# Masks ahead of the root of the norms, integer weights converted on ScalarE, and new orders on every engine

**Profile.** One profiled execution on the slowest core, in us unless ns is written; L12 is line 12 of the kernel. 1 busy time (PEld: TensorE's weight loads), 2 busy tenths in 40 slices (PEclk: granted clock), 3 DMA queues, 4 the chain that ended last, 5 costly groups with the idle time before them and its releaser, 6 DMA issues.

```text
span 105.9 us, 2276 instructions; the slowest of 8 cores (103.1 to 105.9 us)
## 1 busy us (share of the span) xinstructions
PE 93.1 (88%) x717; PEld 61.4 (58%) x717; DVE 73.6 (70%) x280; ACT 49.8 (47%) x118; POOL 47.5 (45%) x101
## 2 busy tenths in 40 slices
PE   4879999969994929999998999979998999999960
PEld 1236867536450303544443646968867998999950
DVE  4626706999996843799997794397356788976571
ACT  2306241248872016899492797527697300133300
POOL 6940299861099887799635000080223002034231
PEclk9999999999999985999999999999999999999999
DMA  1920045622110102100300000000000000000001
GB/s 10 214 97 0 24 104 111 242 60 54 50 40 2 49 6 52 49 3 2 75 0 6 0 3 6 0 0 0 0 0 0 6 0 0 0 0 6 25 28 50
DMA packets 3763, 3.63 MB, mean 34 GB/s; under 512 B 952, under 2 KB 3176, under 8 KB 3752
## 3 DMA queue, kind: packets, MB, share of 16 engines
q1 hardware_dynamic: 3032, 1.99, 7.5%
q10 hardware_dynamic: 592, 1.38, 5.1%
q0 software_dynamic: 128, 0.13, 0.6%
HBM read 1.64 MB, written 0.26 MB: 18 GB/s over the span
## 4 chain that ended last, share of the span: by engine, by line
PE 61%; DVE 15%; POOL 10%; DMA 4%; ACT 3%; issue 3%; POOLq 1%; SPq 0%; ACTq 0%
DVE summed L716 9%; PE bank_s L1169 6%; PE bank_s L959 6%; PE bank_ctx L977 5%; DMA wq<-wq_in 4%; PE bank_s L1130 4%; POOL scales L503 4%; POOL nrm L499 4%; PE bank_s L939 3%; PE bank_s L1179 3%; DVE neg_max L727 2%; PE bank_s L853 2%; PE bank_misc L1010 2%; PE bank_s L1086 2%; PE bank_s L860 2%
## 5 line engine op out<-in xcount | busy, mean ns | idle before, releaser
L716 DVE CUSTOM_DVE_ANT_0 summed<-bank_s,fence 128x384 bf16<-128x384 f32 (+2 forms) x64 | 27.4, 485 | 8.4 <-PE bank_s L939 8.4
L529 POOL TENSOR_TENSOR rstd<-mv,minus_half 128x1 f32<-128x1 f32 x16 | 8.7, 549 | 37.7 <-DVE mv L795 37.5
L613 ACT ACTIVATE probs<-bank_s 128x512 f32<-128x512 f32 x40 | 21.1, 604 | 8.8 <-PE bank_s L959 8.6
L959 PE MATMUL bank_s<-qk_all 128*128 128x384 bf16 (+2 forms) x64 | 14.1, 317 | 0.0
L977 PE MATMUL bank_ctx<-probs,v_aug 128*9 128x512 f32 (+3 forms) x128 | 10.8, 443 | 3.6 <-POOL probs L520 3.6
L939 PE MATMUL bank_s<-qk_all 128*128 128x384 bf16 (+2 forms) x64 | 13.4, 309 | 0.1
L959 PEld LDWEIGHTS bank_s<-qk_all 128*128 128x128 bf16 x64 | 5.6, 103 | 6.7 <-issue 3.4
L798 DVE TENSOR_SCALAR xn<-bank_s,mv,rstd 128x128 f32<-128x128 f32 x16 | 6.5, 409 | 3.8 <-POOL rstd L529 3.6
L520 POOL TENSOR_SCALAR_AFFINE_SELECT probs<-probs 128x512 f32<-128x512 f32 x12 | 7.3, 629 | 2.8 <-ACT probs L613 2.7
L939 PEld LDWEIGHTS bank_s<-qk_all 128*128 128x128 bf16 x64 | 5.2, 100 | 5.7 <-DVE row_max L716 2.4
L1169 PE MATMUL bank_s<-h_sb,pw 128*128 128x128 f32 x42 | 7.9, 298 | 0.0
(11 more groups left out here) (176 smaller groups left out, 191.4 us busy)
## 6 DMA issues: line engine op xcount, KB each, us to landing
qk_all<-parts SPq DMA_DIRECT2D x40, 32.0 KB
wi<-wi_in ACTq DMA_DIRECT2D x1, 576.0 KB, 4.9
wabc<-wabc_in ACTq DMA_DIRECT2D x1, 384.0 KB, 5.7
xT<-xT_in ACTq DMA_DIRECT2D x1, 256.0 KB, 3.4
out<-xn SPq DMA_DIRECT2D x4, 64.0 KB, 1.6
qk_all<-parts ACTq DMA_DIRECT2D x4, 32.0 KB
qk_all<-parts POOLq DMA_DIRECT2D x4, 32.0 KB, 2.4
w<-w_in SPq DMA_DIRECT2D x1, 80.0 KB, 5.4
```

What stands on the lines that cost most here:

```text
L529: nc.gpsimd.tensor_tensor(rstd[:, stage, i:i + 1], mv[:, stage, i, 1:2], minus_half[:, :], ALU.pow)._wait_ge(s_aggr[stage], i + 1).then_in ...
L613: nc.scalar.activation(dst, src, ACT.Exp, scale=SCALE)._wait_ge(s_s2, k + 1).then_inc(s_exp, 1)
L716: last = v.tensor_tensor_reduce(out=parts_of_tile(summed, k, tile)[b][3], in0=scores, in1=fence[:, SEQ - cols:SEQ], scale=1.0, scalar=MASK ...
L959: last = mm(dst, keys_of(n, h)[:, j * P:(j + 1) * P], queries_of(n, h)[:, j * P:SEQ], start=True, stop=not in_psum)
```

**Old kernel.**

| what | value |
|---|---|
| time, median of 3 runs | 107.64 us (107.63 to 107.72) |
| profiled execution | time 107.55 us, span 105.9 us |
| spans of the eight cores | 103.1 to 105.9 us |
| busy TensorE, VectorE, ScalarE, GpSimd | 93.1, 73.6, 49.8, 47.5 us |
| chain that ended last, by engine | PE 61%, DVE 15%, POOL 10%, DMA 4%, ACT 3% |
| GpSimd conversions of integer weights | 9, at 44.99 to 51.97 us, 0.53 + 3.48 + 0.52 us |
| ScalarE `scale_w` x4 | at 50.21 us, 1.28 us |
| TensorE `ctx_back` x4 | at 67.12 us, 0.60 us |

**Computes.**

```python
x = _layernorm(x + attn(x))          # 16 heads of 8, low-rank keys and values, causal softmax, 512 positions
x = _layernorm(x + low_rank_mlp(x))  # 128 -> 32 -> 512, gelu, 512 -> 32 -> 128
x = _layernorm(x + recurrence(x))    # h = h @ A.T + x_t @ B.T, y = h @ C.T; A, B, C divided by their sigma
x = _layernorm(x + gated_mlp(x))     # integer weights / 127; silu(gate) * up, 384 wide
```

```python
v = W.T @ u; v = v / (norm(v) + 1e-12)
u = W @ v;   u = u / (norm(u) + 1e-12)
...
sigma = u @ (W @ v)
```

**Patch.** On GpSimd `mask(0, 0)` and `mask(0, 1)` come ahead of `roots`, the other masks are spread among the scales, and the nine conversions go. ScalarE converts the weights in three instructions of three chunks each; TensorE's waits on them count to 3 instead of 9. `spectral(7)` and what follows from it on ScalarE come behind the last `exp` and the last `pv`. The lists of all engines, and with them the order in which the uses of one PSUM bank follow each other (`MISC`), are new. Beside the lists nothing else changes.

```diff
-LAST_MASKS = [(0, 0), (3, 0), (1, 0), (2, 0), (0, 1), (1, 1), (3, 1)]
+LAST_MASKS = [(0, 0), (1, 0), (3, 0), (2, 0), (0, 1), (1, 1), (3, 1)]
@@ GpSimd
-            def dequant(c):
-                nc.gpsimd.tensor_scalar(wf[:, c, :], wi[:, c, :], DEQUANT, None, ALU.mult)._wait_ge(s_wi, 16).then_inc(s_wf, 1)
-            even_products(); odd_products(); roots(); mask(0, 0); scale(0); scale(1); mask(0, 1); scale(2); scale(3)
-            scale(4); scale(5); scale(6); scale(7); scale(8); scale(9); scale(10); mask(0, 3); mask(0, 2); scale(11)
-            scale(12); scale(13); scale(14); scale(15); scale(16); scale(17); scale(18); scale(19); scale(20)
-            sigma(0); sigma(1); sigma(2); dequant(0); mask(1, 0); dequant(1); dequant(2); dequant(3); dequant(4)
-            dequant(5); dequant(6); dequant(7); mask(1, 1); mask(1, 3); mask(1, 2); dequant(8); mask(2, 0); mask(2, 1)
-            mask(2, 3); mask(2, 2); root(0, 0); root(0, 1); root(0, 2); root(0, 3); root(1, 0); root(1, 1); root(1, 2)
...
+            even_products(); odd_products(); mask(0, 0); mask(0, 1); roots(); scale(0); scale(1); mask(0, 3)
+            mask(0, 2); scale(2); scale(3); scale(4); mask(1, 0); scale(5); scale(6); mask(1, 1); scale(7); scale(8)
+            mask(1, 3); mask(1, 2); scale(9); scale(10); scale(11); scale(12); scale(13); scale(14); scale(15)
+            scale(16); mask(2, 0); scale(17); mask(2, 1); scale(18); mask(2, 3); mask(2, 2); scale(19); scale(20)
+            sigma(0); sigma(1); sigma(2); root(0, 0); root(0, 1); root(0, 2); root(0, 3); root(1, 0); root(1, 1)
...
@@ ScalarE
+            def dequant(c):
+                three = slice(HC * c, HC * c + HC)
+                nc.scalar.activation(wf[:, three, :], wi[:, three, :], ACT.Copy, scale=DEQUANT)._wait_ge(s_wi, 16).then_inc(s_wf, 1)
-            exp(21); copy_half(2, 1); exp(22); exp(23); exp(24); copy_spectral(7); scale_w(0); scale_w(1); scale_w(2)
-            scale_w(3); exp(25); exp(26); exp(27); exp(28); exp(29); exp(30); exp(31); exp(32); exp(33); exp(34)
-            exp(35); exp(36); exp(37); exp(38); exp(39); gelu_table(); copy_power(0); copy_power(1); copy_ctx_back(0)
...
+            exp(38); exp(39); gelu_table(); copy_spectral(7); scale_w(0); scale_w(1); scale_w(2); scale_w(3)
+            copy_power(0); copy_ctx_back(0); copy_ctx_back(1); copy_power(1); copy_power(2); copy_power(3)
...
@@ TensorE
-            s1(11); s1(12); s2(4); max_t(0, 1); s1(13); warm_ctx(5); s1(14); s2(5); warm_ctx(6); spectral(6); s2(6)
-            s1(15); s2(7); s2(8); s1(16); s1(17); s2(9); s1(18); warm_ctx(7); s1(19); warm_ctx(8); warm_ctx(9)
-            warm_ctx(10); max_t(1, 0); pv(0, 0); s1(20); s1(21); pv(0, 1); s1(22); s1(23); s1(24); max_t(1, 1)
-            pv(0, 3); s2(10); s1(25); s2(11); s2(12); s1(26); s2(13); pv(0, 2); s2(14); max_t(2, 0); s1(27); s1(28)
...
-            warm_scores(5); s2(38); ctx_t(2); s2(39); pv(3, 0); pv(3, 1); pv(3, 3); pv(3, 2); power(0); residual(0, 0)
-            residual(0, 1); residual(0, 2); residual(0, 3); last_ctx_t(0); last_ctx_t(1); power(1); ctx_back(0)
...
+            max_t(0, 1); s1(16); warm_ctx(9); warm_ctx(10); s1(17); s2(5); s2(6); s2(7); max_t(1, 0); s2(8); s1(18)
+            s2(9); s1(19); spectral(6); s1(20); s1(21); pv(0, 0); max_t(1, 1); s1(22); s1(23); s2(10); s2(11); s1(24)
+            pv(0, 1); s1(25); s1(26); s2(12); s2(13); s2(14); s1(27); s2(15); max_t(2, 0); s1(28); s2(16); s2(17)
+            s1(29); pv(0, 3); pv(0, 2); s2(18); s2(19); s1(30); s1(31); s1(32); max_t(2, 1); s2(20); s1(33); s2(21)
...
+            pv(3, 3); pv(3, 2); ctx_t(2); warm_scores(2); warm_scores(3); warm_scores(4); warm_scores(5); spectral(7)
+            residual(0, 2); residual(0, 3); last_ctx_t(0); last_ctx_t(1); power(0); ctx_back(0); ctx_back(1); power(1)
...
```

More of the change, by code:

```diff
@@ L88 @@
 MISC = [("spectral", 1), ("spectral", 2), ("spectral", 3), ("spectral", 4), ("max_t", 0, 0), ("spectral", 5),
-        ("max_t", 0, 1), ("spectral", 6), ("max_t", 1, 0), ("max_t", 1, 1), ("max_t", 2, 0), ("ctx_t", 0),
-        ("max_t", 2, 1), ("spectral", 7), ("max_t", 3, 0), ("max_t", 3, 1), ("ctx_t", 1), ("ctx_t", 2),
+        ("max_t", 0, 1), ("max_t", 1, 0), ("spectral", 6), ("max_t", 1, 1), ("max_t", 2, 0), ("max_t", 2, 1),
+        ("max_t", 3, 0), ("ctx_t", 0), ("max_t", 3, 1), ("ctx_t", 1), ("ctx_t", 2), ("spectral", 7),
         ("power", 0), ("power", 1), ("power", 2), ("power", 3), ("power", 4), ("power", 5), ("power", 6),
@@ L530, in root @@
                                         ALU.pow)._wait_ge(s_aggr[stage], i + 1).then_inc(s_root[stage], 1)
-            even_products(); odd_products(); roots(); mask(0, 0); scale(0); scale(1); mask(0, 1); scale(2); scale(3)
-            scale(4); scale(5); scale(6); scale(7); scale(8); scale(9); scale(10); mask(0, 3); mask(0, 2); scale(11)
-            scale(12); scale(13); scale(14); scale(15); scale(16); scale(17); scale(18); scale(19); scale(20)
-            sigma(0); sigma(1); sigma(2); dequant(0); mask(1, 0); dequant(1); dequant(2); dequant(3); dequant(4)
-            dequant(5); dequant(6); dequant(7); mask(1, 1); mask(1, 3); mask(1, 2); dequant(8); mask(2, 0); mask(2, 1)
-            mask(2, 3); mask(2, 2); root(0, 0); root(0, 1); root(0, 2); root(0, 3); root(1, 0); root(1, 1); root(1, 2)
-            root(1, 3); root(2, 0); root(2, 1); root(2, 2); root(2, 3); root(3, 0); root(3, 1); root(3, 2); root(3, 3)
+            even_products(); odd_products(); mask(0, 0); mask(0, 1); roots(); scale(0); scale(1); mask(0, 3)
[3 more added lines that the diff above has]
+            sigma(0); sigma(1); sigma(2); root(0, 0); root(0, 1); root(0, 2); root(0, 3); root(1, 0); root(1, 1)
+            root(1, 2); root(1, 3); root(2, 0); root(2, 1); root(2, 2); root(2, 3); root(3, 0); root(3, 1); root(3, 2)
+            root(3, 3)
         @block.scalar
@@ L669, in silu @@
                 nc.scalar.activation(sil[:, i, :, :], gate, ACT.Silu)._wait_ge(s_gate, i + 1).then_inc(s_sil, 1)
[L670 to L673, removed]
@@ L674, in _ @@
-            exp(21); copy_half(2, 1); exp(22); exp(23); exp(24); copy_spectral(7); scale_w(0); scale_w(1); scale_w(2)
-            scale_w(3); exp(25); exp(26); exp(27); exp(28); exp(29); exp(30); exp(31); exp(32); exp(33); exp(34)
-            exp(35); exp(36); exp(37); exp(38); exp(39); gelu_table(); copy_power(0); copy_power(1); copy_ctx_back(0)
-            copy_ctx_back(1); copy_power(2); copy_power(3); copy_power(4); gelu(0); gelu(1); copy_low(0); gelu(2)
-            copy_low(1); gelu(3); copy_t(1, 0); copy_low(2); silu_table(); copy_low(3); copy_t(1, 1); copy_input(0)
@@ L679, in _ @@
-            copy_power(5); copy_input(1); copy_power(6); copy_t(1, 2); copy_power(7); copy_input(2); copy_t(1, 3)
-            copy_input(3); copy_t(2, 0); silu(0); copy_t(2, 1); copy_t(2, 2); silu(1); copy_t(2, 3); silu(2); silu(3)
+            copy_w1(); place(0); place(1); load_wi(); copy_spectral(3); copy_m4(); copy_spectral(4); dequant(0)
+            copy_max(0, 0); copy_max(0, 1); exp(0); exp(1); exp(2); exp(3); exp(4); dequant(1); copy_spectral(5)
+            dequant(2); copy_max(0, 2); copy_max(0, 3); exp(5); exp(6); copy_half(1, 0); exp(7); exp(8); exp(9)
@@ new lines, in _ @@
+            copy_spectral(6); copy_half(1, 1); exp(10); exp(11); exp(12); exp(13); exp(14); copy_half(2, 0); exp(15)
+            exp(16); exp(17); exp(18); exp(19); copy_half(2, 1); exp(20); exp(21); exp(22); exp(23); exp(24); exp(25)
+            exp(26); exp(27); exp(28); exp(29); exp(30); exp(31); exp(32); exp(33); exp(34); exp(35); exp(36); exp(37)
+            exp(38); exp(39); gelu_table(); copy_spectral(7); scale_w(0); scale_w(1); scale_w(2); scale_w(3)
+            copy_power(0); copy_ctx_back(0); copy_ctx_back(1); copy_power(1); copy_power(2); copy_power(3)
@@ L682, in _ @@
+            copy_power(4); gelu(0); gelu(1); copy_low(0); gelu(2); copy_low(1); gelu(3); copy_low(2); copy_power(5)
+            copy_t(1, 0); silu_table(); copy_low(3); copy_input(0); copy_power(6); copy_t(1, 1); copy_t(1, 2)
+            copy_input(1); copy_power(7); copy_input(2); copy_t(1, 3); copy_input(3); copy_t(2, 0); copy_t(2, 1)
+            silu(0); silu(1); copy_t(2, 2); silu(2); copy_t(2, 3); silu(3)
         @block.vector
@@ L821, in product @@
                 v.tensor_tensor(hid2[:, i, :, :], up, sil[:, i, :, :], ALU.mult)._wait_ge(s_up, i + 1).then_inc(s_hid2, 1)
[L822 to L835, removed]
@@ L836, in _ @@
-            aggr(1, 0); norm(1, 0); moments(1, 1); aggr(1, 1); norm(1, 1); moments(1, 2); aggr(1, 2); norm(1, 2)
[L837 to L844, removed]
+            reduce(0); reduce(1); reduce(2); reduce(3); reduce(4); reduce(5); negate(0, 0); negate_low(0, 0)
@@ new lines, in _ @@
+            reduce(6); reduce(7); reduce(8); reduce(9); reduce(10); negate(0, 1); reduce(11); reduce(12)
+            negate_low(0, 1); reduce(13); reduce(14); reduce(15); negate(1, 0); negate_low(1, 0); reduce(16)
```

(74 more changed lines are left out.)

**Outcome.** Change in run time: -3.4%.

| | before | after |
|---|---|---|
| time, median | 107.63 us (4 runs, 107.40 to 107.72) | 103.78 us (4 runs, 103.34 to 104.84) |
| ratio | 1 | 0.966, 95% interval 0.958 to 0.974 |
| profiled span of the slowest core | 105.9 us | 102.3 us |
| spans of the eight cores | 103.1 to 105.9 us | 99.8 to 102.3 us |

The account below looks back on a forecast made before the run. Between 29 and 65 us a chain through GpSimd was taken to hold the kernel, TensorE and VectorE close behind. Sum: 107.6 - 3.8 + 1.2 = 105.0 us, 8 in 10 within 103.0 to 107.0.

Parts of the forecast that it names:

- Both idle times of TensorE go, 3.6 us: TensorE ahead of the first and third pv: idle 1.40 and 2.23 us, both to vanish as masks come earlier.
- The lower clock's cost goes too, 1.3 us: Stretch after 29 to 40 us, granted clock 0.90: about 1.3 us of its cost (0.1 of 13 us) should go.
- VectorE becomes the limit, so 3.8 of 4.9 us stay: Attention stage: VectorE, busy 7.59 us of 11 and 10.72 of 13, takes over as limit; 3.8 of 4.9 us kept.
- 1.2 us is given back behind the last pv: Before the transposes back: four warm matmuls, context transpose, last spectral step, its copy and four scalings cost 1.2 us.
- Conversions are off the path on GpSimd and free on ScalarE: Nine conversions leave GpSimd, off the path there; three of about 0.5 us on ScalarE fall mostly into idle time.
- The new orders of the last 40 us are neutral: Last 40 us of the kernel: the new orders were taken as neutral, adding nothing to the sum.
- The strongest way to the other side: Late quad 0 exponentials delay masks and root, postponed spectral step holds power chain and recurrence: 108.6 us; slower 0.14.

**Why the prediction was right, and where it was wrong.**

Forecast were 105.0 us and a range of 103.0 to 107.0; measured were 103.78 us.

**The main cause of the measured 3.85 us** is that TensorE no longer waits on GpSimd's masks (3.6 to 4.0 us on every core before, nothing after), since these no longer stand behind the root, the scales and the conversions, and since the other engines' new orders leave it work until the masks are there. TensorE's waits on one core before and one after whose first s1 starts alike, at 14.6 and 14.7 us (window 24 to 66 and 24 to 70 us; each row: who, for whom, us in total, times, longest):

```profile
PE bank_ctx L977 <- POOL probs L520: 3.9, 3, 2.2
PE bank_misc L1010 <- DVE neg_max L731: 1.0, 2, 0.6
PE bank_s L959 <- DMA qk_all<-max_rows: 1.0, 1, 1.0
```

```profile
PE bank_s L961 <- DMA qk_all<-max_rows: 1.5, 1, 1.5
PE bank_misc L1117 <- ACT pw L541: 0.2, 1, 0.2
PE bank_misc L1117 <- ACT wn L577: 0.2, 1, 0.2
```

In the attention stage 5.9 us of waits became 1.5 (the two of 0.2 us lie behind it). With the root alone moved back ahead of the masks the kernel took 109.17 us, 5.4 more, and the whole gain was gone. That is the price under the new orders, in which the root's operands are ready 15.1 us behind the first score on the slowest core, and not 12.5 us as before. The gain needs three parts together: with the first quad's masks alone moved ahead in the kernel before, the next quad's pv waited 3.75 us (0.74 and 3.01) and the kernel took 108.16 us (one run); with GpSimd's masks of quads 0 and 1 among the scales but the spectral step in its old place TensorE waited 2.9 to 4.9 us for sigma and the kernel took 111.87 us; with GpSimd's whole order and the spectral step postponed but TensorE's, ScalarE's and VectorE's orders otherwise old, it took 107.18 us. In that last kernel the three cores at the full clock were some 2 us faster than before, from the first s1 to the end, and the five at a lower clock hid it. How the last 3.4 us divide between TensorE's order, ScalarE's and VectorE's was not tried, nor were their new orders with GpSimd's old list.

- **Both idle times of TensorE go, 3.6 us**: right in size. The margin was misjudged: the third pv was to be reached near 41.5 us and the last masks to end near 38.6, 2.9 us ahead; the pv came at 39.41, 0.6 us behind the mask that it needs (38.77), and the last mask ended at 39.36.
- **The lower clock's cost goes too, 1.3 us**: wrong. The two cores of the kernel before that had the lower clock (0.92 from 28 to 50 us) took 31.7 and 31.6 us from first to last pv, the six at the full clock 31.9. The slower matmuls only filled time in which the others waited, for the maxima (0.8 to 1.3 us) and the next masks (up to 0.4). Where TensorE had less to wait for, the lower clock did cost: with GpSimd's order and the late spectral step alone, 1.6 us between two cores with nearly the same waits (32.11 and 30.50 us).
- **VectorE becomes the limit, so 3.8 of 4.9 us stay**: wrong in size, and half right in mechanism. From 29 to 40 us VectorE and TensorE are both full (10.69 and 10.89 of 11 us). The new wait is another one, SyncE's issue queue, 1.5 us. The stage up to the last pv became 5.1 us shorter from its first pv, and 5.3 us from the first score on those two cores. Part of this is work that left the stage (see the next point): 1.3 us, and up to 0.9 us more for the four idle matmuls. Like for like 3.1 to 4.0 us were gained. That the forecast 3.8 lies in there is partly luck: it counted 1.3 us of clock that was no cost and took off 1.1 us for VectorE, and the two nearly cancel.
- **1.2 us is given back behind the last pv**: the mechanism is right and the size was 1.7. The step that failed is the account: the context transpose, the four idle matmuls and the spectral step were charged behind the last pv and not credited ahead of it, where they no longer stood. With the transpose and the spectral step put back ahead, the stage behind the pv was 1.4 us shorter, the stage ahead of it 1.6 us longer (1.3 us by the two items, 0.3 us by a wait that came before them), and the time was 103.46 us, the same within what was measured. The uncredited 1.3 us are enough for what the sum missed: -3.8 + 1.2 = -2.6 us was forecast, and -5.3 + 1.7 = -3.6 us measured on those two cores (spans 103.2 and 99.8 us).
- **Conversions are off the path on GpSimd and free on ScalarE**: right, nearly. With them back on GpSimd behind sigma the kernel took 103.70 us. In their old place in the kernel before, ahead of the masks of quad 1, a pv of that quad waited up to 0.4 us on four cores. And with seven of them and all 21 scales ahead of the masks of quad 1, and the root delayed, a pv waited 3.01 us.
- **The new orders of the last 40 us are neutral**: not contradicted. Without the transpose and the spectral step the part behind the last pv took 41.0 us against 40.7 before, and the four idle matmuls are in the 41.0; the orders alone were not tried.
- **The strongest way to the other side** (late exponentials hold the early masks, these hold the root, and the power chain waits for the postponed spectral step) did begin: the two early masks waited 2.61 and 0.87 us for the exponentials, and the root began 4.5 us later, 1.9 us of it by the later start of that core. But the masks hardly held it: the second ended at 33.62 and the squared norms that the root reads came at 33.46, as TensorE's new list makes them later. The lateness cost nothing, as sigma (ready at 54.8 us) was now wanted only at 61.3.

**What to carry to other kernels.**

On an engine that works in order, rank the list by who waits soonest, for every round of the work: here the first round's items moved ahead gave nothing while the second round's still stood behind the long ones. Moving a small urgent item ahead of a long one moves the long one's consumer too, and that consumer has to be put where the new time suits it. When work changes sides of a landmark, charge it on one side and credit it on the other; and take a lower clock's cost from cores of the same run that did not have it, not from the clock times the stretch.

**What the runs showed that was not expected.**

VectorE's small negation of the maxima (128x8) takes 0.17 us, or up to 1.56 us. In these traces the long ones are those that began while GpSimd's 1.81 us memset was running, and they end with the memset. Slowest core of the kernel before, VectorE and then GpSimd:

```profile
20.39 1.38 DVE L727 TENSOR_SCALAR neg_max<-row_max 128x8 bf16<-128x8 f32 x1
```

```profile
19.94 1.81 POOL L453 MEMSET qk_all<- 128x2048 f32 x1
```

The negation ends at 21.77 and the memset at 21.75. On another core of the same run it began at 18.75, 0.14 us ahead of its memset, and took 0.17 us. Four of the eight cores before were held up so and TensorE with them: from the first s1 to the first pv they took 16.9 to 17.1 us, the others 15.8 to 16.0. In the kernel after seven cores were held up, by 0.9 to 1.3 us, and the slowest core almost not (0.33 us), so part of the difference between the two slowest cores is this. By the Trainium skill, page "SBUF — State Buffer", section "Who interferes with whom", VectorE in a two-port mode, which a tensor_scalar may enter, and GpSimd take a shared pair of ports for a whole instruction, and whoever issues second blocks fully. Where the negation came second the trace agrees (1.08 to 1.56 us instead of 0.17); where it came first the memset shows no delay to judge by, as it started 0.12 us behind GpSimd's work before it in either case. VectorE's reductions ran beside the same memset at their usual 0.28 to 0.69 us. No run here took the overlap away, so its cause was read from the traces and not tried.

The second is the clock. With the root moved back ahead of the masks a wait of 4.76 us went with a granted clock of 0.81 in the stretch from 29 to 40 us (between its levels of 1.2 and 2.4 GHz). With GpSimd's order and the late spectral step put into the kernel before, waits of 1.2 and 1.8 to 2.3 us, 8 us apart, went with a clock of 0.87 from 40 to 53 us on five cores; on the other three, with waits of 1.2 and 1.2 to 1.7 us in the same program, it stayed at 1.00. So a wait taken from TensorE can be worth more than its length: with the root moved back the median core took 4.5 us longer from its first s1 to the end of its last pv, where the waits had grown by 3.3 to 4.2 us (4.76 us new, 0.6 to 1.5 us of the wait for the maxima gone).
